# Another split of a kernel's last output tile: 384 and 128 tokens, over its last five chunks

### Which function is being tuned?

```
x: (8, 512, 2048) float32; one adapter per batch row
result = einsum('bsd,od->bso', x, base_weight) + base_bias
h      = einsum('bsd,brd->bsr', x, lora_A_w[adapter])
lora   = einsum('bsr,bor->bso', h, lora_B_w[adapter])
out    = x + result + lora
```

### What was edited?

The point of splitting moves from token 256 to token 384, and five chunks instead of three are summed in two sides. The bank, the order and the waits stay as they are.

```diff
-TAIL = 3
+TAIL, SPLIT = 5, 384
...
-            sp.dma_start(out_t[TILES - 1, :, 0:S // 2], stage[:, (TILES - 1) % STAGE, 0:S // 2]).then_inc(last_stored, DMA)
+            sp.dma_start(out_t[TILES - 1, :, 0:SPLIT], stage[:, (TILES - 1) % STAGE, 0:SPLIT]).then_inc(last_stored, DMA)
...
-            act.dma_start(out_t[TILES - 1, :, S // 2:S], stage[:, (TILES - 1) % STAGE, S // 2:S]).then_inc(last_stored, DMA)
+            act.dma_start(out_t[TILES - 1, :, SPLIT:S], stage[:, (TILES - 1) % STAGE, SPLIT:S]).then_inc(last_stored, DMA)
...
-            second = stage[:, n % STAGE, S // 2:S]
-            dve.wait_ge(first_half_summed, 1)
+            second = stage[:, n % STAGE, SPLIT:S]
+            dve.wait_ge(first_side_summed, 1)
...
-            take(n, 0, S // 2)
-            nc.vector.scalar_tensor_tensor(second, banks[n % BANKS][:, S // 2:S], bias_sb[:, n:n + 1],
-                                           x_raw[:, n, S // 2:S], ALU.add, ALU.add).then_inc(rest_taken, 1)
+            take(n, 0, SPLIT)
+            nc.vector.scalar_tensor_tensor(second, banks[n % BANKS][:, SPLIT:S], bias_sb[:, n:n + 1],
+                                           x_raw[:, n, SPLIT:S], ALU.add, ALU.add).then_inc(rest_taken, 1)
...
-            nc.vector.tensor_tensor(second, banks[TAIL_BANK][:, S // 2:S], second, ALU.add).then_inc(taken, 1)
+            nc.vector.tensor_tensor(second, banks[TAIL_BANK][:, SPLIT:S], second, ALU.add).then_inc(taken, 1)
...
-                first, end = side * S // 2, (side + 1) * S // 2
+                first, end = ((0, SPLIT), (SPLIT, S))[side]
                 for c in range(CHUNKS - TAIL, CHUNKS):
```

More of the change, by code:

```diff
@@ L166, in build_program @@
         taken = sem("taken")
-        first_half_summed = sem("first_half_summed")
+        first_side_summed = sem("first_side_summed")
         rest_taken = sem("rest_taken")
@@ L495, in _ @@
                 if side == 0:
-                    last.then_inc(first_half_summed, 1)
+                    last.then_inc(first_side_summed, 1)
             last.then_inc(w_used, 1)
```

### What does the profiler show before the change?

How to read it: one execution, slowest core, us unless ns; L and a number is a source line. 1 busy time by engine, 2 the same in 40 slices (tenths; PEclk the granted TensorE clock), 3 DMA queues, 4 the chain that set the end, 5 groups by cost and what they waited for, 6 DMA issues and landing times.

```text
span 191.0 us, 2423 instructions; the slowest of 8 cores (190.1 to 191.0 us)
## 1 busy us (share of the span) xinstructions
PE 187.3 (98%) x883; PEld 151.4 (79%) x883; DVE 87.8 (46%) x116; ACT 47.3 (25%) x56; POOL 13.0 (7%) x28
## 2 busy tenths in 40 slices
PE   7999999999999999999999999999999999999994
PEld 5788888888868888777887788888888888888883
DVE  0576997866497877229615041240606032150102
ACT  2365715333631322033201222201222222110000
POOL 1000510100000000002411010010101000010100
PEclk9999999999999999999999999999999999999999
DMA  4997999987333333302775309062451001010101
GB/s 129 263 300 237 369 307 311 353 223 290 112 110 110 110 113 110 110 0 80 275 250 159 120 0 241 39 174 100 124 154 54 1 0 55 0 60 0 55 0 55
DMA packets 9212, 26.51 MB, mean 139 GB/s; under 512 B 1280, under 2 KB 1680, under 8 KB 9072
## 3 DMA queue, kind: packets, MB, share of 16 engines
q1 hardware_dynamic: 7344, 20.91, 36.1%
q0 software_dynamic: 1424, 5.12, 7.5%
q10 hardware_dynamic: 432, 0.33, 0.5%
HBM read 22.16 MB, written 4.19 MB: 138 GB/s over the span
## 4 chain that ended last, share of the span: by engine, by line
PE 97%; DVE 1%; issue 0%; DVEq 0%
PE bank L377 91%; PE bank L397 3%; PE bank L387 2%; PE bank L392 1%; PE bank L492 1%; DVE stage L276 0%; DVE stage L368 0%; DVE stage L364 0%; PE bank L445 0%; PE bank L446 0%; DVEq L367 0%; DVEq L366 0%; DVEq L362 0%; DVEq L361 0%
## 5 line engine op out<-in xcount | busy, mean ns | idle before, releaser
L377 PE MATMUL bank<-x_hi,w_hi 128*128 128x512 f32 x253 | 84.6, 391 | 0.0
L377 PE MATMUL bank<-x_lo,w_hi 128*128 128x512 f32 x253 | 84.0, 389 | 0.0
L377 PE MATMUL bank<-x_hi,w_lo 128*128 128x512 f32 x253 | 84.0, 389 | 0.0
L258 ACT CAST w_hi<-w_raw 128x1024 fp32r<-128x1024 f32 (+1 forms) x33 | 33.1, 1002 | 101.4 <-PE bank L377 97.2
L377 PEld LDWEIGHTS bank<-x_hi,w_hi 128*128 128x128 f32 x253 | 47.3, 188 | 11.7 <-issue 2.0
L377 PEld LDWEIGHTS bank<-x_hi,w_lo 128*128 128x128 f32 x253 | 47.5, 188 | 9.9
L377 PEld LDWEIGHTS bank<-x_lo,w_hi 128*128 128x128 f32 x253 | 47.5, 188 | 9.7
L276 DVE SCALAR_TENSOR_TENSOR stage<-bank,bias_sb,x_raw 128x512 f32<-128x512 f32 (+1 forms) x16 | 11.3, 732 | 71.3 <-PE bank L377 60.4
L320 DVE TENSOR_TENSOR w_lo<-w_raw,w_hi 128x1024 fp32r<-128x1024 f32 (+1 forms) x33 | 37.7, 1161 | 13.3 <-ACT w_hi L258 13.3
L232 POOL DMA_DIRECT2D out_t<-stage x15 | 8.2, 545 | 132.7 <-DVE stage L276 132.2
L339 DVE TENSOR_TENSOR x_third<-x_rest 128x512 bf16<-128x512 f32 x16 | 10.7, 689 | 0.8
(11 more groups left out here) (52 smaller groups left out, 34.8 us busy)
## 6 DMA issues: line engine op xcount, KB each, us to landing
w_raw<-w_late SPq DMA_DIRECT2D x18, 512.0 KB, 4.1
w_raw<-w_early SPq DMA_DIRECT2D x15, 448.0 KB, 12.0
x_raw<-x_t SPq DMA_DIRECT2D x16, 256.0 KB, 11.8
out_t<-stage POOLq DMA_DIRECT2D x15, 256.0 KB, 2.8
w_raw<-w_early SPq DMA_DIRECT2D x1, 256.0 KB, 5.0
w_raw<-w_early ACTq DMA_DIRECT2D x1, 192.0 KB, 4.5
out_t<-stage SPq DMA_DIRECT2D x1, 128.0 KB, 1.7
out_t<-stage ACTq DMA_DIRECT2D x1, 128.0 KB, 1.7
```

What stands on the lines that cost most here:

```text
L258: nc.scalar.copy(hi_of(i), raw_of(i)).then_inc(hi_done, 1)
L377: return pe.matmul(banks[n % BANKS][:], ws[:, i % RING, col * P:(col + 1) * P], xs[:, c, :], start=start, stop=stop)
```

### How long did it take before?

| what | before |
|---|---|
| three runs | 193.19, 192.76, 214.62 us (median 193.19) |
| the profiled execution: its time, and the span of its slowest core | 192.57 us, span 191.0 us |
| spans of the eight cores | 190.1 to 191.0 us |
| PE busy | 187.3 us (98%) |
| DVE, ACT, POOL busy | 87.8 us (46%), 47.3 us (25%), 13.0 us (7%) |
| granted TensorE clock, mean of a core | 0.998 to 1.000 of full speed |
| stores of the last tile | 2 of 128 KB, median 1.7 us from issue to landing |

### What was expected?

The prediction took TensorE's matmul stream, then the last addition and last store, to bound the end. The stream's growth of about 0.9 us less 0.2 us given back made +0.7 us: 193.9 us, range 192.8 to 195.8.

### Did it help?

Change in run time: +0.21%.

| what | before | after |
|---|---|---|
| median of 15 runs | 192.90 us | 193.33 us |
| ratio after to before, 95% interval | | 1.0021 [1.0012, 1.0030] |
| profiled execution: its time, span of its slowest core | 192.57 us, 191.0 us | 193.25 us, 191.7 us |
| spans of the eight cores | 190.1 to 191.0 us | 190.9 to 191.7 us |
| PE busy | 187.3 us (98%) | 187.3 us (98%) |

The change costs 0.2%, about 0.4 us. Three of the 15 executions of each kernel took 214 us or more; they count in the medians and are left out of every ratio here.

What follows compares the result with a forecast made beforehand.

Steps and rivals of the forecast that it cites:

- the forecast of +0.7 us: Whole end of the kernel: the stream grows by about 0.9 us, 0.2 us comes back, giving 193.9 us, slightly slower.
- TensorE's stream was to grow by 0.9 us: Matmuls at the end: 3.51 us removed, 2.60 us of 384-column and 1.79 us of 128-column matmuls added.
- 15 x 0.119 = 1.79 us: Second side: fifteen 128-column matmuls start 0.119 us apart, the closest that weight loads had been seen to start.
- 0.2 us was to come back: Behind the stream: the last addition loses less than half of its 0.42 us and the last store halves, together 0.2 us.
- TensorE's stream, the last addition and the last store set the end: End of the kernel: matmuls until 188.36 us, a 0.42 us addition and the store count; first-side work runs beside them.
- neutral on a straight line of distance against width: Matmuls at the end: with 0.173 us per 384 columns and 0.065 per 128, the stream changes by +0.07 us, giving 193.1 us.
- narrow matmuls wait for their weights at nearly 0.119 us: Second side: every matmul brings a 0.191 us weight load whatever its width, so 128-column matmuls start nearly 0.119 us apart.
- the first side's longer VectorE pass is covered: VectorE on the first side: its pass, 0.483 us for 256 columns before, grows but hides beside the longer second side.
- The 193.9 us: Whole kernel: the predicted time after the change, +0.7 us, with chance 0.95 for within 2%.
- the strongest way to a slower end: Second side: 128-column matmuls stream no faster than 512-column ones, 15 x 0.227 = 3.41 us, giving 195.5 us; slower by over 2%: chance 0.04.

### Why was the prediction right in its mechanism and wrong in two of its sizes?

The main cause: each float32r matmul on 128 tokens brings its own load of 128 weight columns, and such loads follow each other no closer than 0.111 us, while 128 tokens alone need 0.060. With only the first half of the weight columns loaded and used in these fifteen matmuls, and nothing else changed, their distance fell from 0.111 to 0.060 us and the stream by 0.68 us; with half the tokens (64 instead of 128) it stayed at 0.111. The stream at the end thus grows by 0.74 us; an earlier and shorter last addition and a smaller last store give back 0.35 us; the measured loss is 0.2%, 0.4 us.

The step that failed is the size of two terms in the forecast of +0.7 us. TensorE's stream was to grow by 0.9 us, with the fifteen narrow matmuls (128 tokens each) at 15 x 0.119 = 1.79 us; they took 1.51 us from the first start to the last, 1.62 with 0.11 for the last one, and the stream grew by 0.74. Behind the stream 0.2 us was to come back; it was 0.35. Step by step:

- That TensorE's stream, the last addition and the last store set the end, with VectorE's work on the first side beside them, is right for the kernel after: its chain of waits shows only these, and the sum of their terms over all cores, +0.39 us, is the time measured. For the kernel before it was not quite so: its last addition began 0.17 us behind the end of VectorE's pass over the second side, just as in the run with half the weight columns, where that pass ended 0.15 us after TensorE (188.68 against 188.53 us). In the kernel after it began 0.10 us behind the end of TensorE's last matmul, in the kernel before 0.15. Freeing it of VectorE is the 0.05 us by which it comes sooner; with five chunks and the split left at token 256, 0.04 us of that came alone.
- That removing two chunks at full width for 384 and 128 columns would be neutral on a straight line of distance against width is right as bookkeeping. The 384-column matmuls came at 0.175 us (0.173 forecast), and five chunks split at 256 lengthened the end by only 0.03 us.
- That narrow matmuls wait for their weights at nearly 0.119 us is the right mechanism, the size too high. 0.119 was only the closest that loads had been seen, and 256 tokens had set it, not the load: it lies on the line of 0.060 for 128 tokens and 0.175 for 384. That the load's own distance, 0.111, is so near to it is luck; the trace before could only show that it was no longer than 0.119. And the load was not yet the limit between the first two narrow matmuls, which stand only 0.06 us apart.
- The 0.2 us given back by the last addition and the last store was too low. The addition and the issue behind it shrank by 0.13 us, the store of 64 KB instead of 128 KB by 0.17 us, and the addition began 0.05 us sooner: 0.35 us.
- That the first side's longer VectorE pass is covered is right with five chunks, where VectorE sat idle 0.68 us before the last addition. It hangs on the five chunks: with three split at 384 the last addition waited for VectorE and began 0.17 us later behind the last matmul's start than with five.
- The 193.9 us also started from 193.19, a median of three runs; fifteen gave 192.90. Of the 0.57 us between 193.9 and 193.33, 0.29 is this base, about 0.15 the stream and about 0.15 the part given back.
- That a 128-column matmul streams no faster than one of 512, the strongest way to a slower end, did not come: 0.111 us against 0.227.

The Trainium skill (TensorE: Matmul & The Clock Gate, section "LDWEIGHTS (loading the stationary operand)") gives a load as its columns divided by 1.2 ns, whatever the rows: 107 ns for 128 columns, 53 ns for 64. The traces agree in the distance, 0.111 us for 128 columns, and in the difference, a recorded load 52 ns shorter for 64; the recorded loads themselves are longer, 188 and 136 ns. By that rule in place of 0.119 the forecast of the narrow matmuls would have been 15 x 0.107 = 1.61 us, an estimate, against the 1.62 us above.

### What carries over to other kernels?

Price a matmul in a stream as the larger of two distances, that of its moving columns and that of its weight load, and look for rows at both ends; a straight line through widths that hide the load says nothing about widths that don't. A recorded load's length is no such price: 0.19 us here, where loads followed each other at 0.111. A last side too narrow to hide its weight loads can cost more on TensorE than its shorter addition and store give back: here 256 tokens (0.119 us) just hide them, while five chunks with a last side of 128 tokens ended 0.39 us later and with 64 tokens 0.63 us later. The last side also has to last as long as VectorE's passes beside it: three chunks with a last side of 128 tokens were too short for that, by 0.17 us. When an effect is smaller than the spread between cores, add up the end of every core from a common event instead of comparing slowest cores.

### What did the runs show of the hardware?

Where the load sets the distance, the number of tokens makes no difference: 128 and 64 tokens both gave 0.1115 us. The last store's time from issue to the end of the span follows its size only weakly: 2.06 us for 128 KB, 1.89 for 64 KB, 1.81 for 32 KB. A straight line through these leaves about 1.7 us for a store of no bytes, an estimate; no smaller store was run.
